# First layer of a graph network: gates kept in their PSUM bank, node types compared straight from PSUM

## The diff under test

The gates were written by ScalarE from `ps_gate` to a buffer `gated` in SBUF, with a 49th column of ones, so that the message could take the weight column with it in one multiplication. Now ScalarE writes them in place in `ps_gate`, VectorE reads them there for 48 columns, and ScalarE copies the weight column by itself; GpSimd waits for that copy too (`weight_ready`), and TensorE's next gates wait for the message instead of the gates. The node types were copied by ScalarE from `ps_z` to `type_row` (bf16) and compared there; now VectorE compares float32 values in `ps_z` with the partition's number.

```diff
--- before.py
+++ after.py
@@ -706,13 +706,11 @@
         in_window = sb("in_window", [P, 2, GE], BF16)
         is_high = sb("is_high", [P, GE], BF16)
         z_masked = sb("z_masked", [P, GE], BF16)
-        type_row = sb("type_row", [Z, GE], BF16)
         is_type = sb("is_type", [Z, GE], BF16)
         of_dst = sb("of_dst", [P, 2, TILES, DW])
         emb_prod = sb("emb_prod", [P, TILES, G])
         adapt = sb("adapt", [P, TILES])
         cw_adapt = sb("cw_adapt", [P, TILES])
-        gated = sb("gated", [P, TILES, MW])
         in_block = sb("in_block", [P, TILES, BINS], BF16)
         own_rank = sb("own_rank", [P, TILES, BINS])
         running = sb("running", [P, BINS])
@@ -743,7 +741,6 @@
         z_rows = sem("z_rows")
         z_masked_ready = sem("z_masked_ready")
         z_spread = sem("z_spread")
-        type_row_ready = sem("type_row_ready")
         type_ready = sem("type_ready")
         pre_ready = sem("pre_ready")
         silu_ready = sem("silu_ready")
@@ -763,6 +760,7 @@
         rank_ready = sem("rank_ready")
         place_ready = sem("place_ready")
         source_ready = sem("source_ready")
+        weight_ready = sem("weight_ready")
         msg_ready = sem("msg_ready")
         node_ready = sem("node_ready")
         sum_ready = sem("sum_ready")
@@ -802,7 +800,7 @@
                 if tt.chunk is not None:
                     load_back(sp, tt)
 
-            sp.wait_ge(zeroed, 4)
+            sp.wait_ge(zeroed, 3)
             all_turns(sp, turn, lambda first: landed(sp, first))
             late_sums(sp, lambda tt: load_back(sp, tt), lambda first: landed(sp, first))
 
@@ -810,6 +808,7 @@
             def turn(tt):
                 wait_in_loop(pool, c, place_ready, tt.g + 1)
                 wait_in_loop(pool, c, source_ready, tt.g + 1)
+                wait_in_loop(pool, c, weight_ready, tt.g + 1)
                 wait_in_loop(pool, c, msg_ready, tt.g + 1)
                 for k in range(TILES):
                     nc.gpsimd.indirect_dma_start(t["sorted_rows"], bass.IndirectOffsetOnAxis(ap=place[tt.u][:, k:k + 1], axis=0),
@@ -823,19 +822,13 @@
             def gate(g, s):
                 act.wait_ge(gates_ready, g + 1)
                 act.wait_ge(adapt_ready, g + 1)
-                if not isinstance(g, int) or g >= 1:
-                    act.wait_ge(msg_ready, g)
                 for k in range(TILES):
-                    last = act.activation(gated[:, k, 0:H], ps_gate[:, k * H:(k + 1) * H], ACT.Identity, bias=cw_adapt[:, k:k + 1],
+                    last = act.activation(ps_gate[:, k * H:(k + 1) * H], ps_gate[:, k * H:(k + 1) * H], ACT.Identity, bias=cw_adapt[:, k:k + 1],
                                           scale=c["cw_all"][:, bass.DynSlice(g, 1), k:k + 1].rearrange("p g k -> p (g k)"))
                 last.then_inc(gated_ready, 1)
 
             def turn(tt):
                 g, s, u = tt.g, tt.s, tt.u
-                act.wait_ge(z_spread, g + 1)
-                if tt.after(1):
-                    act.wait_ge(type_ready, g)
-                act.activation(type_row[:], ps_z[0:Z, :], ACT.Copy).then_inc(type_row_ready, 1)
                 if tt.after(1):
                     gate(g - 1, 1 - s)
                 act.wait_ge(pre_ready, g + 1)
@@ -849,8 +842,10 @@
                     act.wait_ge(scattered[u], tt.uses4 * (16 * TILES))
                 act.activation(row[:, u, :, MW], c["src_all"][:, bass.DynSlice(g, 1), :].rearrange("p g k -> p (g k)"),
                                ACT.Copy).then_inc(source_ready, 1)
-
-            act.wait_ge(zeroed, 4)
+                act.wait_ge(of_dst_ready, g + 1)
+                act.activation(row[:, u, :, H], of_dst[:, s, :, H], ACT.Copy).then_inc(weight_ready, 1)
+
+            act.wait_ge(zeroed, 3)
             all_turns(act, turn, lambda first: None)
             gate(NG - 1, 1)
 
@@ -862,7 +857,7 @@
             def gates(g, s):
                 wait_in_loop(pe, c, silu_ready, g + 1)
                 if not isinstance(g, int) or g >= 1:
-                    wait_in_loop(pe, c, gated_ready, g)
+                    wait_in_loop(pe, c, msg_ready, g)
                 for k in range(HALF):
                     last = pe.matmul(ps_gate[:, 0:TILES * H].rearrange("p (b k f) -> p b k f", b=2, k=HALF)[:, :, k, :],
                                      c["silu"][:, s, k * P:(k + 1) * P], c["w2b"][:], start=True, stop=True)
@@ -881,7 +876,7 @@
             def types(g):
                 wait_in_loop(pe, c, high_ready, g + 1)
                 if not isinstance(g, int) or g >= 1:
-                    wait_in_loop(pe, c, type_row_ready, g)
+                    wait_in_loop(pe, c, type_ready, g)
                 for b in range(2):
                     last = pe.matmul(ps_z[:, b * 512:(b + 1) * 512], c["z_table"][:], is_high[0:HIGH, b * 512:(b + 1) * 512],
                                      start=True, stop=True)
@@ -941,13 +936,13 @@
                                      start=(k == 0), stop=(k == SUM_TILES - 1))
                 last.then_inc(sum_ready, 1)
 
-            pe.wait_ge(zeroed, 4)
+            pe.wait_ge(zeroed, 3)
             types(0)
             all_turns(pe, turn, started_ranks)
             gates(NG - 1, 1)
             wait_in_loop(pe, c, added, NG - FIRST_SUM + 4)
             emb_of_src(NG - 1)
-            wait_in_loop(pe, c, gated_ready, NG)
+            wait_in_loop(pe, c, msg_ready, NG)
             late_sums(pe, late, lambda first: None)
 
         def vector_all(v):
@@ -976,7 +971,8 @@
                 v.wait_ge(gated_ready, g + 1)
                 if not isinstance(g, int) or g >= 4:
                     v.wait_ge(scattered[u], uses4 * (16 * TILES))
-                v.tensor_tensor(row[:, u, :, 0:MW], gated[:], of_dst[:, s, :, 0:MW], ALU.mult).then_inc(msg_ready, 1)
+                v.tensor_tensor(row[:, u, :, 0:H], of_dst[:, s, :, 0:H], ps_gate[:, 0:TILES * H].rearrange("p (t f) -> p t f", t=TILES),
+                                ALU.mult).then_inc(msg_ready, 1)
 
             def nodes_of(tt):
                 v.wait_ge(back_in[tt.u], tt.sums4 * 16 + 16)
@@ -1010,8 +1006,10 @@
                     adapts(g - 1, 1 - s)
                 if tt.chunk is not None:
                     nodes_of(tt)
-                v.wait_ge(type_row_ready, g + 1)
-                v.tensor_scalar(is_type[:], type_row[:], c["iota_pf"][0:Z, :], None, ALU.is_equal).then_inc(type_ready, 1)
+                v.wait_ge(z_spread, g + 1)
+                if tt.after(1):
+                    v.wait_ge(emb_ready, g)
+                v.tensor_scalar(is_type[:], ps_z[0:Z, :], c["iota_pf"][0:Z, :], None, ALU.is_equal).then_inc(type_ready, 1)
 
                 v.wait_ge(block_ready, g + 1)
                 v.wait_ge(ranked, g + 1)
@@ -1041,10 +1039,9 @@
                     add(tt.n - 1, tt.b - 1 if not tt.static else (tt.n - 1) % BINS, (ps_gate, ps_pre_all)[tt.s][0:P, 0:MW]).then_inc(added, 1)
 
             v.memset(attr[:], 0.0).then_inc(zeroed, 1)
-            v.memset(gated[:], 1.0).then_inc(zeroed, 1)
             v.tensor_copy(ps_iota_blocks, c["iota_rowf"][:, 0:BINS]).then_inc(zeroed, 1)
             v.tensor_copy(ps_iota, c["iota_rowf"][:]).then_inc(zeroed, 1)
-            v.wait_ge(zeroed, 4)
+            v.wait_ge(zeroed, 3)
             v.sem_inc(added, 4)
             high_and_window(0, 0, 0)
             all_turns(v, turn, start_ranks)
```

## What the kernel has to compute

```python
gate = silu(edge_attr @ W1.T + b1) @ W2.T + b2            # [E, 48]
ei, ej = emb[atom_z[src]], emb[atom_z[dst]]               # 119 types, 32 wide
gate = gate + sum(ei * (ej @ adaptW.T), axis=-1, keepdims=True)
cw = where(distances < 6, 0.5 * (cos(pi * distances / 6) + 1), 0)
mj = node_mult[dst]
msg = gate * h[dst] * (cw * mj)[:, None]
agg = segment_sum(msg, src)                               # N nodes
tot = segment_sum(mj, src)
agg = agg / clip(tot, 1e-8)[:, None]                      # then residual and layernorm
```

## The kernel as it stood

| | |
|---|---|
| time, median of 3 | 9288.35 us (9284.66 to 9289.26) |
| the profiled execution | 9290.12 us, span 9288.3 us |
| busy: PE, DVE, ACT, POOL | 5594.6, 5131.5, 2136.1, 6294.6 us |
| is_type's source copied out of PSUM (line 838, x404) | 413.3 us, 1023 ns each |
| gates (line 829, x3232) | 954.1 us, 406 ns each |
| scatters (line 815, x3232) | 3240.7 us, 1003 ns each |

### Profiler output for the unedited kernel

One profiled execution on the slowest core, in us unless ns is written; L12 is line 12 of the kernel. 1 busy time (PEld: TensorE's weight loads), 2 busy tenths in 40 slices (PEclk: granted clock), 3 DMA queues, 4 the chain that ended last, 5 costly groups with the idle time before them and its releaser, 6 DMA issues. The chain is left out here.

```text
span 9288.3 us, 167719 instructions
## 1 busy us (share of the span) xinstructions
PE 5594.6 (60%) x48548; PEld 4868.9 (52%) x48548; DVE 5131.5 (55%) x10933; ACT 2136.1 (23%) x5528; POOL 6294.6 (68%) x6472
## 2 busy tenths in 40 slices
PE   3666668888888888888897533333333333333332
PEld 3555557777777777777895433333333333333332
DVE  8766678888888888888445333333333333333333
ACT  0444444444444444444003200000000000000000
POOL 0677777777777777777200477777777777777775
PEclk9888888888888888888558655555555555555555
DMA  3444344444454444445222111111111111111111
GB/s 116 114 104 104 103 109 129 129 128 128 129 131 128 128 129 127 130 128 128 65 60 101 49 20 20 20 20 20 20 20 20 20 20 20 20 20 20 20 20 27
DMA packets 563957, 682.11 MB, mean 73 GB/s; under 512 B 198467, under 2 KB 425563, under 8 KB 562331
## 3 DMA queue, kind: packets, MB, share of 16 engines
q1 hardware_dynamic: 342875, 497.92, 20.4%
q0 software_dynamic: 206848, 162.58, 8.8%
q10 hardware_dynamic: 14144, 20.52, 0.6%
HBM read 565.14 MB, written 115.30 MB: 73 GB/s over the span
## 5 line engine op out<-in xcount | busy, mean ns | idle before, releaser
L1805 POOL DMA_INDIRECT e_rows_of<-h_rows,e_turn_row x3232 | 3049.0, 943 | 1699.5 <-issue 895.7
L815 POOL DMA_INDIRECT sorted_rows<-e_row,e_place x3232 | 3240.7, 1003 | 1244.8 <-issue 975.4
L1855 PE MATMUL e_ps_sum<-e_rows_of,e_same 128*128 128x48 f32 x6464 | 1462.1, 413 | 2585.0 <-DMA e_rows_of<-h_rows,e_turn_row 2585.0
L1855 PEld LDWEIGHTS e_ps_sum<-e_rows_of,e_same 128*128 128x128 f32 x6464 | 1408.9, 330 | 2638.2 <-issue 2638.2
L1878 DVE SCALAR_TENSOR_TENSOR agg<-e_ps_sum,in_first,agg 128x48 f32 x404 | 108.2, 268 | 2800.8 <-PE e_ps_sum L1855 2800.8
L1888 DVE TENSOR_SCALAR e_same<-e_ps_iota,pack_all 128x128 f32<-128x128 f32 x3232 | 1065.7, 402 | 0.0
L1835 ACT ACTIVATE e_turn_row<-row_all 128x8 int32 x400 | 83.4, 208 | 3912.8 <-DMA e_rows_of<-h_rows,e_turn_row 3912.8
L829 ACT ACTIVATE e_gated<-e_ps_gate,e_cw_adapt,cw_all 128x48 f32<-128x48 f32 x3232 | 954.1, 406 | 43.5 <-DVE e_cw_adapt L972 40.9
L838 ACT ACTIVATE e_type_row<-e_ps_z 119x1024 bf16<-119x1024 f32 x404 | 413.3, 1023 | 2083.0 <-PE e_ps_z L900 2065.8
L886 PE MATMUL e_ps_z<-e_is_high,z_table 104*128 104x512 bf16 x808 | 289.0, 445 | 762.7 <-DVE e_is_high L956 760.6
L931 PE MATMUL e_ps_emb<-e_back,e_in_node 128*128 128x49 f32 x5920 | 710.7, 275 | 0.0
(11 more groups left out here) (197 smaller groups left out, 7425.3 us busy)
## 6 DMA issues: line engine op xcount, KB each, us to landing
e_ids<-ids SPq DMA_DIRECT2D x808, 256.0 KB
e_back<-sorted_rows SPq DMA_DIRECT2D x400, 250.0 KB
e_attr<-in_attr SPq DMA_DIRECT2D x808, 80.0 KB
e_ids<-ids SPq DMA_DIRECT2D x404, 128.0 KB
sorted_rows<-e_row,e_place POOLq DMA_INDIRECT x3232
e_rows_of<-h_rows,e_turn_row POOLq DMA_INDIRECT x3232, 2.4
e_window<-window_rows SPq DMA_DIRECT2D x404, 60.8 KB
h_rows<-n_h ACTq DMA_DIRECT2D x26, 768.0 KB, 3.5
```

The costliest lines, as they stand in the source:

```text
L815: nc.gpsimd.indirect_dma_start(t["sorted_rows"], bass.IndirectOffsetOnAxis(ap=place[tt.u][:, k:k + 1], axis=0), row[:, tt.u, k, :], None). ...
L1805: nc.gpsimd.indirect_dma_start(rows_of[:, s, k, :], None, t["h2"], bass.IndirectOffsetOnAxis(ap=turn_row[s][:, k:k + 1], axis=0)).then_inc ...
L1855: last = pe.matmul(ps_sum[u % 2][:, 0:H], same[:, u % 2, k, :], rows_of[:, u, k, :], start=(k == 0), stop=(k == TILES - 1))
```

## Forecast, written ahead of the run

GpSimd's scatters were taken to bound the kernel where the change acts, at 10.47 us a turn; VectorE's added time was to vanish in its wait, and 0.04 us less stretch over 404 turns gave 9288 - 16 = 9272 us, between 9230 and 9350 us.

## On the chip

The kernel needs nearly the same time, 0.32% less.

The changed kernel takes 9257.4 us, the median of 8 runs (9255.56 to 9263.11), against 9287.71 us before (also 8 runs). The ratio is 0.9968 with a 95% interval from 0.9957 to 0.9979: 30 us, or 0.32%, faster. The profiled span fell from 9288.3 to 9255.1 us.

The account below looks back on a forecast made before the run.

Parts of the forecast that it names:

- GpSimd bounds the stage, VectorE has slack: Where the change acts: GpSimd's scatters take 10.47 us a turn; VectorE waits 0.87 us at place, needing about 9.60 us.
- is_type costs 0.73 us more: VectorE's is_type: 0.49 us becomes about 1.2 us for a float32 read of 1024 columns from PSUM.
- VectorE's chain grows from 9.60 to 10.33 us a turn, just under GpSimd's 10.47 us, so the added time disappears in that wait: VectorE's turn: 0.73 us added gives 10.33 us, below GpSimd's 10.47 us, so it should vanish in the wait at place.
- The loss of stretch beside is_type is worth 0.04 us a turn, 16 us in all: GpSimd's scatters beside is_type: about 0.04 us less a turn, 16 us less over 404 turns.
- The rest is neutral, 9272 us: Whole kernel: only the 16 us lost beside is_type counts, 9288 - 16 = 9272 us.
- The way to a slower kernel: VectorE's chain outgrows GpSimd's: 10.7 us in 296 turns adds 0.23 us each, 68 us, about 9356 us; slower 0.25.
- The gates and the extra semaphore wait are off the path: Waits: no new one seems to bind; GpSimd's additional semaphore wait should be hidden in its 0.30 us between scatters.

Follow-up runs that it names:

- gates half alone: Changed kernel with the types' copy and the fast 16-bit is_type put back, gates and message staying as changed: 9288.83 us, ratio 0.9999.

## Review

### Why the prediction was right, and what it lacked

The main cause: before the change the first layer's turns go at the pace of GpSimd's 3232 scatters, 0.957 us each plus 0.30 us between them, and VectorE's fast 16-bit comparisons in SBUF lengthen (stretch) a scatter that they run beside. The change took one of the three such comparisons of a turn, is_type, into a slow float32 read of PSUM, and the longer work on VectorE moved the other two to places where they stretch less. The scatters' busy time fell from 3240.7 to 3179.2 us, GpSimd's idle time rose by 27.5 us, and the kernel went from 9287.71 to 9257.4 us (ratio 0.9968, 0.9957 to 0.9979). Put in alone, the new is_type gave 9265.55 us (0.9972); the gates in PSUM alone gave 9288.83 us beside 9288.67 us (0.9999). From about turn 203 of 404 on the changed kernel goes at VectorE's pace, about 10.4 us a turn, which is still under the 10.46 us of before.

- *GpSimd bounds the stage, VectorE has slack.* Right for the kernel before, and for the changed one up to about turn 203. VectorE's busy time in 1000 us rose from 827 to 906 us, and the kernel got faster. What it paid with was its wait for landed scatters, before it writes the row numbers of the next ones (place): 238.1 us between 1600 and 4600 us before, none after.
- *is_type costs 0.73 us more.* Nearly: 491 to 1279 ns, 0.79 us.
- *VectorE's chain grows from 9.60 to 10.33 us a turn, just under GpSimd's 10.47 us, so the added time disappears in that wait.* The size was near: without that wait VectorE took 10.47 us a turn in turns 108 to 202 and 10.37 us behind. What failed is that GpSimd's turn was held fixed: with less stretch it fell to 10.30 us in turns 108 to 202. So VectorE's chain became the longer one, and the time by which a message was done ahead of its first scatter fell from 16.9 us in turn 110 to 0.8 us in turn 206.
- *The loss of stretch beside is_type is worth 0.04 us a turn, 16 us in all.* Right: counted over all scatters it was 15.3 us before and nothing after. With a slow PSUM comparison put ahead of the fast is_type of the kernel before, the scatter beside the slow one took 0.95 us and the one beside the fast one 1.17 us.
- *The rest is neutral, 9272 us.* This is the term that was missing: the gain was 30 us, not 16. The two other fast comparisons, is_high and in_window, come later against the scatters, and the stretch beside them fell by 46.0 us in 404 turns, while GpSimd idles 28.4 us more. That leaves 17.6 us. The kernel before with its fast is_type kept and only a slow comparison added on VectorE, 0.88 us a turn, shows such a shift alone: 9276.12 us, about 13 us faster than before (0.9977 to 0.9995).
- *The way to a slower kernel* was VectorE's chain growing past GpSimd's, to 10.7 us. It did grow past GpSimd's new pace, but it came out about at the old one of 10.46 us (10.47 us while ready messages lasted, 10.37 us behind), so the kernel is not slower. That margin was small, and that the range of 9230 to 9350 us holds the result says little beside a change of 30 us. Nor did VectorE's chain cost anything against a shorter one: with half of is_type left out of the changed kernel GpSimd's waits were gone, stretch came back in their place, and the kernel took 9256.31 us, the same.
- *The gates and the extra semaphore wait are off the path.* Right: with the gates half alone the idle time before the scatters stayed at 1244.6 us (1244.8 before), and the scatters at 1002 ns.

By stages, in the traces the scatters of turns 0 to 107 took 7.4 us less, those of turns 108 to 202 14.7 us less, and the rest 11.4 us less. The middle part is spent once: VectorE's messages came no faster there (10.47 us a turn beside 10.48), and GpSimd used up the messages that lay ready.

How large the shifted part is depends on where the comparisons happen to fall, as the table in the last section shows; it is not a property of the change. That the gain consists of these two parts rests on the counts in the traces and on the run with the slow comparison; the 17.6 us by themselves were not isolated in the changed kernel. From turn 203 on the counts say only how GpSimd fills the time that VectorE's chain leaves it.

On the kind of operation, the Trainium skill's page "SBUF — State Buffer", section "Who interferes with whom", says that VectorE's two-port modes (tensor_scalar is among the operations that can enter them) contend with GpSimd, while an instruction with at most one SBUF input outside these modes does not. The Trainium skill's page "VectorE: DVE Perf Modes", section "Why PSUM operands drop a tier", says that a PSUM operand rules those modes out. The traces agree: 0.49 us and a stretched scatter from SBUF, 1.28 us and a plain 0.96 us from PSUM.

### What to carry to other kernels

Where GpSimd's scatters set the pace, count their durations above the shortest one and look for what VectorE does beside them: a "fast" VectorE comparison can be the expensive one, and a slower form that leaves GpSimd alone can pay if VectorE waits anyway. A wait that takes up added work does not make the added work neutral: it moves everything behind it, and that can be worth as much as the effect that was aimed at. Count it over all turns before putting a size on the change. And when the pacing engine gets faster, compare the others with its new pace: follow, turn by turn, how far ahead the other one's results are done. Where that lead is used up, the pace has changed hands.

### What was not expected of the hardware

How much a scatter is stretched depends on the moment at which the pair is_high and in_window (about 0.48 us each, back to back) begins. Sorted by the start of is_high after the start of the latest scatter, to the nearest 0.1 us (five of the fourteen rows), the mean added time of that scatter and the next, after turn 108, read from the timelines:

| start of is_high after a scatter's start | before | half of is_type left out |
|---|---|---|
| 0.0 us | 0.07 us (12 turns) | 0.06 us (36) |
| 0.2 us | 0.24 us (25) | 0.25 us (19) |
| 0.4 us | 0.43 us (29) | 0.44 us (18) |
| 0.6 us | 0.19 us (13) | 0.19 us (33) |
| 1.1 us | 0.58 us (32) | 0.58 us (22) |

In these rows the two kernels agree to 0.02 us, so the moment decides, and 0.2 us of shift can be worth 0.2 us a turn. No scatter took over 1.62 us in these traces. The comparison can be the one that waits, too: is_high takes 0.48 us at most moments, but 0.66 us in the 16 turns of the kernel before in which it begins 0.5 us after a scatter's start. The Trainium skill's page "SBUF — State Buffer", section "Who interferes with whom", says that the one of the two that comes second is blocked for the whole instruction of the first. The rows look finer than that: where is_high begins with the scatter, the pair of 0.9 us costs the scatter 0.07 us and is_high still takes 0.48 us, so by the rows neither is held for the whole of the other. What a scatter does at which moment, these runs do not show.

The message read two SBUF operands before and one after; with the gates half alone, which has that difference, the scatters stayed at 1002 ns. That form of the message does not lengthen a scatter here by an amount that can be seen.
